# Quantised activations turned by DMA, first gate steps by 128 tokens, four spill buffers, and a new order of some side work

## The diff under test

The quantised x of tiles 1 to 7 is turned by four DMA transposes issued by SyncE; `int2` and `clip2` work in halves at steps 2 to 5. Tile 0's first three gate steps go by 128 tokens, and its magic rounding is shared by ScalarE and GpSimd. The spill goes through the four rows of `x1in[:, 0]`. In tile 7 the maxima of the last two w_down blocks are taken later, and the last output projections stand in another order. In tile 0 GpSimd does tile 2's layer norm and the weight rounding ahead of the residual bias. At the end of the gate stage, Silu of the last step waits for the gate half alone, and the maxima are merged in one reduction; the first rounding of h is done by VectorE, and the row scales follow later.

```diff
+INT2_AT, CLIP2_AT = (2, 4), (3, 5)
+SPILLS_BEFORE_TURN = 4
+        def spill_buffer(n):
+            return x1in[:, 0, n % SUBS, :]
@@ SyncE
-                for par in range(2):
-                    load_y(i, par)
+            def turn_x(t):
+                after(sp, "gate_up", t - 2)
+                for s in range(SUBS):
+                    if s % 2 == 0:
+                        after(sp, "clip2", t, s // 2)
+                    sp.dma_start_transpose(xqT[:, t % 2, :, s * P:(s + 1) * P], xq[:, s, :])\
+                      .then_inc(sem(f"xq_turned{t % 2}"), 16)
+            for t in range(TILES - 2):
+                load_y(t // 2, t % 2)
+                turn_x(t + 1)
             for t in range(SLOTS, TILES):
                 for it in range(IT):
+                    if t == SLOTS and it == SPILLS_BEFORE_TURN:
+                        turn_x(TILES - 1)
                     after(sp, "h", t, it)
...
@@ GpSimd, tile 0 and tile 7
                 if begins(t):
+                    ln1(t + 2)
+                    ln1_out(t + 2, par)
+                    w_round(t, 1)
                     res_bias(par, nth)
-                else:
-                    w_round(t, 0)
+                    return
                 if ends(t):
-                    w_round(t, 1)
                     ln2_(t - 1)
                     norm2_first()
+                    w_round(t, 0)
+                    w_round(t, 1)
                     return
...
+            for k in (1, 3):
+                after(pool, "norm2", 0, k)
+                row = x1in[:, 0, k, :]
+                pool.tensor_scalar(row, row, col(INVX), ROUND, ALU.mult, ALU.add).then_inc(sem("first_magic_pool"), 1)
@@ ScalarE, gate stage
-                        after(act, "gate_up", t, it)
+                        if last and par and it == IT - 1:
+                            act.wait_ge(sem("last_gate"), 1)
+                        else:
+                            after(act, "gate_up", t, it)
...
-                        if not (last and par) and it in (8, 9):
-                            xq_copy(t + 1, 1 - par, it - 8)
@@ VectorE, tile 7
                 inv_sum(t, 1, 0)
-                w_max(t, 0, [0, 1])
                 x1(t - 1, 0, 1)
...
                 inv_sum(t, 3, 0)
-                w_max(t, 1, [0, 1])
                 x1(t - 1, 0, 2)
...
-                w_inv(t, 0)
-                w_inv(t, 1)
                 o_trail(t, 0)
                 o_trail(t, 1)
                 pT_copy1(t, 6)
-                for k in range(SUBS):
-                    ln2_max(t - 1, k)
+                ln2_max(t - 1, 0)
+                ln2_max(t - 1, 1)
+                w_max(t, 0, [0, 1])
+                w_inv(t, 0)
+                ln2_max(t - 1, 2)
+                ln2_max(t - 1, 3)
                 ln2_run(t - 1)
                 o_trail(t, 2)
                 o_trail(t, 3)
+                w_max(t, 1, [0, 1])
+                w_inv(t, 1)
@@ VectorE, gate stage and behind it
-                        if not (last and par) and it == 4:
-                            int2(t + 1, 1 - par)
-                        if not (last and par) and it == 5:
-                            clip2(t + 1)
+                        if not (last and par) and it in INT2_AT:
+                            int2(t + 1, 1 - par, i + par, INT2_AT.index(it))
+                        if not (last and par) and it in CLIP2_AT:
+                            clip2(t + 1, CLIP2_AT.index(it))
...
+                if isinstance(t, int) and t == 0:
+                    if m:
+                        dve.wait_ge(sem("first_magic3"), m)
+                    else:
+                        dve.wait_ge(sem("scale_h"), 1)
+                        link(dve.tensor_scalar(hs[:, 0, a:b, :], hs[:, 0, a:b, :], col(INVH), ROUND, ALU.mult, ALU.add))
@@ TensorE
+            def first_gate(s, it):
+                pe.wait_ge(sem("first_xq_act"), s + 1)
+                toks = slice(s * P, (s + 1) * P)
+                for part in range(2):
+                    for k in range(KT):
+                        m = pe.matmul(ps[:, 2 * GU_BANK[it] + part, toks],
+                                      wguT[:, k, part * I + it * P:part * I + (it + 1) * P],
+                                      xqT[:, 0, k, toks], start=(k == 0), stop=(k == KT - 1))
+                if s == SUBS - 1:
+                    done(m, "gate_up")
...
-                        after(pe, "xq_copy", t - 1)
-                    for it in range(IT):
+                        landed(pe, f"xq_turned{par}", SUBS * (i + 1 if par else i))
+                    for it in range(FIRST_ITS if begins(t) else 0, IT):
...
-                        if not (last and par) and it == 7:
-                            xq_T(t + 1)
```

More of the change, by code:

```diff
@@ L464, in _ @@
               .then_inc(sem("ld_sw"), 16)
-            with sp.Fori(0, TILES // 2 - 1) as i:
-                for par in range(2):
-                    load_y(i, par)
+            def turn_x(t):
[8 more added lines that the diff above has]
+                turn_x(t + 1)
             for t in range(SLOTS, TILES):
                 for it in range(IT):
+                    if t == SLOTS and it == SPILLS_BEFORE_TURN:
+                        turn_x(TILES - 1)
                     after(sp, "h", t, it)
                     n = (t - SLOTS) * IT + it
-                    sp.dma_start(h_dram[t - SLOTS, :, it, :], hst[:, n % 2, :]).then_inc(sem(f"st_h{n % 2}"), 16)
+                    sp.dma_start(h_dram[t - SLOTS, :, it, :], spill_buffer(n)).then_inc(sem(f"st_h{n % SUBS}"), 16)
             spilled = (TILES - SLOTS) * IT
-            landed(sp, "st_h0", (spilled + 1) // 2)
-            landed(sp, "st_h1", spilled // 2)
+            for b in range(SUBS):
+                landed(sp, f"st_h{b}", (spilled + SUBS - 1 - b) // SUBS)
             for t in range(TILES - SLOTS):
@@ L799, in _ @@
                      "abs_dev")
+            w_whole(TILES - 1, 1)
             act.activation(col(SPARE_ACT), col(MAGIC), ACT.Silu)
-            act.wait_ge(sem("scale_x"), 2)
+            act.wait_ge(sem("scale_x"), 1)
             def first_magic2():
-                for k in range(SUBS):
+                for k in (0, 2):
                     after(act, "norm2", 0, k)
                     row = x1in[:, 0, k, :]
-                    done(act.activation(row, row, ACT.Identity, bias=col(MAGIC), scale=col(INVX)),
-                         "magic2" if k >= 2 else "first_magic2")
+                    act.activation(row, row, ACT.Identity, bias=col(MAGIC), scale=col(INVX))\
+                       .then_inc(sem("first_magic_act"), 1)
             def magic2(t, par, hf):
@@ L814, in magic2 @@
                 done(act.activation(rows, rows, ACT.Identity, bias=col(MAGIC), scale=col(INVX)), "magic2")
[L816 to L820, removed]
             def first_copy(s):
                 act.wait_ge(sem("first_xq_T"), s + 1)
-                src = ps[:, 4 + s, :].bitcast(BF16)[:, 0:KT * P].rearrange("p (k n) -> p k n", k=KT)
+                src = ps[:, 6 + s % 2, :].bitcast(BF16)[:, 0:KT * P].rearrange("p (k n) -> p k n", k=KT)
                 act.activation(xqT[:, 0, :, s * P:(s + 1) * P], src, ACT.Copy).then_inc(sem("first_xq_act"), 1)
             first_magic2()
-            for s in range(SUBS - 1):
+            act.wait_ge(sem("scale_x"), 2)
+            for s in range(SUBS):
                 first_copy(s)
@@ L858, in out_body @@
                     for m, (a, b) in enumerate(PIECES):
+                        if first and par == 0 and m == 0:
+                            continue
                         if last and m == 0:
@@ L861, in out_body @@
                         blk = (hs[:, par, a:b, :] if last else pick_slot(t)[:, a:b, :])
-                        done(act.activation(blk, blk, ACT.Identity, bias=col(MAGIC), scale=col(INVH)), "magic3")
+                        ins = act.activation(blk, blk, ACT.Identity, bias=col(MAGIC), scale=col(INVH))
+                        if first and par == 0:
+                            ins.then_inc(sem("first_magic3"), 1)
+                        else:
+                            done(ins, "magic3")
             pairs(act, out_body)
@@ L1083, in first_half @@
                 x_trail(1, 3)
-                for k in range(1, SUBS - 1):
+                for k in range(1, SUBS):
                     inv_sum(0, k, 1)
-                for k in range(SUBS):
-                    ln1_stats(2, 0, 2, k)
             def tile(t, par, nth2, first):
@@ L1120, in tile @@
                     if s == ("T", 3) and nth2 is not None:
+                        for k in range(SUBS if begins(t) else 0):
+                            ln1_stats(t + 2, par, nth2, k)
                         ln1_mean(t + 2)
@@ L1282, in first_round2 @@
                 for k in range(SUBS):
-                    last_k = k == SUBS - 1
-                    dve.wait_ge(sem("magic2" if k >= 2 else "first_magic2"), k % 2 + 1)
```

(112 more changed lines are left out.)

21 lines of the change are left out of this document (9 added, 12 removed).

## The computation

```python
def act_fake_quant(x, clip):          # one scale for the WHOLE tensor
    scale = sigmoid(clip) * max(abs(x)) / 127
    return clip_(round(x / scale), -128, 127) * scale

x = x + attention(layernorm(x), ctx, ctx)         # 16 heads of 32, softmax over 77 keys
y = act_fake_quant(layernorm(x))
gate = y @ weight_fake_quant(w_gate).T            # I = 1408, scale per row
up   = y @ weight_fake_quant(w_up).T
h    = act_fake_quant(silu(gate) * up)
x    = x + h @ weight_fake_quant(w_down).T
```

## Where the time went without the edit

| | us |
|---|---|
| median of 3 runs (lowest, highest) | 645.92 (644.67, 646.3) |
| profiled execution: time / span | 644.24 / 642.6 |
| TensorE matmul busy | 596.6 (93%) |
| VectorE busy | 508.7 (79%) |
| ScalarE busy | 405.8 (63%) |
| GpSimd busy | 248.6 (39%) |
| gate stage, 386 to 552 us: TensorE / VectorE / ScalarE busy | 162.85 / 138.68 / 87.24 |
| mean granted TensorE clock | 0.994 |

### Profiler output for the unedited kernel

The page is one execution under the profiler, slowest core; times in us unless marked ns, Lnnn a source line. Parts: engine busy times, 40 slices in busy tenths (PEclk is TensorE's granted clock), DMA queues, the critical chain, the costliest instruction groups (busy, mean ns, idle before and its releaser), DMA issues.

```text
span 642.6 us, 11253 instructions
## 1 busy us (share of the span) xinstructions
PE 596.6 (93%) x3608; PEld 366.4 (57%) x3608; DVE 508.7 (79%) x1029; ACT 405.8 (63%) x1111; POOL 248.6 (39%) x294
## 2 busy tenths in 40 slices
PE   6999899989999999899987979999999989999996
PEld 4756577776767777768665544444444434343442
DVE  6979498696896986968857776888988877787986
ACT  2583596777966967778777654646565544599600
POOL 4247869478586695785534910000000000000110
PEclk9999899999999999999999998999999999999999
DMA  8802413533335235133173232111101033279657
GB/s 289 313 2 86 147 53 106 140 132 87 80 132 132 83 104 141 65 89 100 67 224 107 90 100 77 60 65 67 67 0 65 0 132 147 83 289 266 113 99 183
DMA packets 35569, 73.61 MB, mean 115 GB/s; under 512 B 20019, under 2 KB 21043, under 8 KB 30272
## 3 DMA queue, kind: packets, MB, share of 16 engines
q1 hardware_dynamic: 34304, 65.42, 30.7%
q0 software_dynamic: 1216, 7.61, 6.2%
HBM read 45.83 MB, written 22.55 MB: 106 GB/s over the span
## 4 chain that ended last, share of the span: by engine, by line
PE 49%; DVE 20%; ACT 12%; DMA 7%; issue 6%; POOL 5%; DVEq 0%; ACTq 0%; SPq 0%; POOLq 0%
PE ps L1754 20%; ACT pr L684 7%; PE ps L1471 7%; PE ps L1793 6%; PE ps L1539 3%; DVE stats L949 3%; PE ps L1570 3%; DVE nmx L991 3%; DMA out<-x1in 2%; PE ps L1556 2%; PE ps L1560 2%; PE ps L1504 1%; PE ps L1783 1%; DMA wdT<-stage 1%; POOL res L565 1%
## 5 line engine op out<-in xcount | busy, mean ns | idle before, releaser
L1754 PE MATMUL ps<-xqT,wguT 128*128 128x512 bf16 x704 | 156.5, 382 | 1.5 <-DVE hst L1337 0.8
L684 ACT ACTIVATE pr<-ps,nmx 128x77 f32<-128x77 f32 x512 | 135.6, 370 | 18.9 <-DVE nmx L991 18.4
L1754 PEld LDWEIGHTS ps<-xqT,wguT 128*128 128x128 bf16 x704 | 67.8, 98 | 86.8 <-DVE hs L1337 4.0
L843 ACT ACTIVATE sg<-ps,sgu_x 128x512 f32<-128x512 f32 x88 | 60.5, 687 | 79.1 <-PE ps L1754 73.0
L625 POOL DMA_DIRECT2D out<-x1in x7 | 6.8, 976 | 246.9 <-DVE x1in L1383 246.9
L1570 PE MATMUL ps<-wo,oT 128*128 128x512 f32 x384 | 99.5, 405 | 1.9 <-DVE oT L1020 0.7
L1471 PE MATMUL ps<-xT,wq 128*128 128x512 f32 x384 | 96.0, 399 | 2.7 <-DVE qT L981 1.2
L1471 PEld LDWEIGHTS ps<-xT,wq 128*128 128x128 f32 x384 | 69.7, 188 | 23.8 <-issue 5.0
L1570 PEld LDWEIGHTS ps<-wo,oT 128*128 128x128 f32 x384 | 69.6, 189 | 19.6 <-issue 3.2
L1793 PE MATMUL ps<-wdT,wguT 128*128 128x512 bf16 x308 | 67.2, 379 | 2.4 <-DVE wguT L1376 2.4
L559 POOL TENSOR_TENSOR pr<-pr,inv 128x512 f32<-128x512 f32 x64 | 67.4, 1054 | 5.0
(11 more groups left out here) (141 smaller groups left out, 911.4 us busy)
## 6 DMA issues: line engine op xcount, KB each, us to landing
res<-x SPq DMA_DIRECT2D x8, 1024.0 KB, 5.3
out<-res SPq DMA_DIRECT2D x8, 1024.0 KB, 4.2
x1in<-out SPq DMA_DIRECT2D x8, 1024.0 KB, 4.9
xin<-x SPq DMA_DIRECT2D x7, 1024.0 KB, 6.5
out<-x1in POOLq DMA_DIRECT2D x7, 1024.0 KB, 8.1
stage<-w_gu SPq DMA_DIRECT2D x11, 512.0 KB, 3.7
h_dram<-hst SPq DMA_DIRECT2D x22, 256.0 KB, 2.0
hs<-h_dram SPq DMA_DIRECT2D x2, 2816.0 KB, 11.5
```

The source lines that it names most:

```text
L684: m = act.activation(pr[:, k, h * KEYS:(h + 1) * KEYS], src, ACT.Exp, bias=nmx[:, k, at:at + 1], scale=-1.0, **sums)
L843: done(act.activation(sg[:, n % 2, :], ps[:, 2 * GU_BANK[n], :], ACT.Silu, scale=sgu_x[:, it:it + 1]), "silu")
L1754: m = pe.matmul(ps[:, 2 * GU_BANK[n] + part, :], wguT[:, k, part * I + it * P:part * I + (it + 1) * P], xqT[:, par, k, :], start=(k == 0), ...
```

## Expected

The prediction took TensorE to set the pace where the change acts, and summed 645.9 - 11 - 1 - 3 - 1.5 = 629.4 us, range 624 to 637 us.

## Measured

The kernel now needs 2.6% less time.

The changed kernel takes 629.03 us (median of 4 runs, 626.86 to 631.53) against 646.11 us (644.67 to 647.12) for the kernel before: ratio 0.9739, 95% interval 0.9696 to 0.9781. The spans of the two profiled executions differ by 642.6 - 625.1 = 17.5 us.

| part | before | after | gained |
|---|---|---|---|
| attention, to the matmul of x's maximum | 379.87 | 376.29 | 3.58 |
| from there to the first filler behind the gate stage | 171.84 | 159.20 | 12.64 |
| from there to the end | 90.89 | 89.61 | 1.28 |

The account below looks back on a forecast made before the run.

Parts of the forecast that it names:

- The turn of x: Gate stage: DMA queue takes over TensorE's transposes and its stand before them; 14.9 us leave the path, 11 us counted.
- The ceiling: Gate stage: 7 x 1.07 us of transposes plus 7.4 us of standing for VectorE's clip, 14.9 us in all.
- The reason for the discount: Gate stage: 11 of 14.9 us counted, as VectorE's products and maxima nearly match the matmuls and PSUM bank waits should grow.
- The new transfers have time: Gate stage: clipping ends about half way through a tile of some 20 us; a DMA transpose lands 4.6 us after issue.
- the very way to a slower kernel that the forecast named: Gate stage: DMA transposes over 3 us each behind the late clip, TensorE waits about 3 us at seven tiles; about 650 us.
- The first gate steps: Tile 0, steps by 128 tokens: begin about 2 us earlier, but GpSimd's slower rounding delays the last quarter; 1 us gained.
- Tile 7: VectorE's 2.71 and 1.25 us weight waits and two 1.62 us maxima, 7.2 us, move to idle time; 3 us gained.
- The passage to the down stage: Between gate and down: earlier last Silu, one maximum fewer and first rounding on VectorE save 1.5 us.
- Tile 0: GpSimd does tile 2's layer norm before residual bias: tile 1 gains the norm earlier, first residual sum waits longer; 0 us.

## Looking back

### Why the prediction was right, and where its steps were not

Forecast were 629.4 us, 16.5 us gained; measured were 629.03 us, 17.1 us gained. The main cause is that TensorE no longer turns the quantised x: with only that put back the gate stage was 8.5 us longer and the kernel took 639.21 us. It pays only together with the earlier rounding of the first half: with that rounded late again and the turn still by DMA the kernel took 640.35 us. In the middle of the gate stage a tile takes 20.35 us before, 20.36 us with TensorE turning behind the earlier rounding, 20.34 us with DMA turning behind the late rounding, and 19.11 us with both.

The total came out closer than its terms. The forecast gave too much to the turn of x, and two things of which it knew nothing made up for that; their size was luck.

**The turn of x: 11 us forecast, 7.4 to 8.3 us measured.** The forecast added seven transposes of 1.07 us and 7.4 us of waits for the clip to a ceiling of 14.9 us, and took 3.9 us off, as waits for free PSUM banks should grow. The ceiling was mis-sized. The next matmul starts 0.9 us after the transposes do, so seven of them occupy 6.3 us, and 16 transposes a tile added as mere work made the body of the gate stage (all behind tile 0's third step) 5.0 us longer. The turn by TensorE, put back whole, made it 8.3 us longer, so all the standing is worth 3.3 us. The 7.4 us were the sum of 5.5 us of weight loads and 1.9 us of matmuls, and a weight load that waits while the matmuls before it still run costs little; 1.7 of the 1.9 us stood at the last tile, where the spill caused them. The reason for the discount did not come true either: the waits for VectorE's products, and so for a free bank, were 4.0 and 1.7 us of weight loads and 0.8 us of matmuls before, and 4.5, 0.3 and 0.6 us after.

**What made up for it: two things that the forecast did not count.** It gave the four spill buffers no term. In the kernel before, VectorE stood 2.52 us for the store of a spilled block, rounded the last tile's x late, and TensorE's transposes came 22.95 us after those of the tile before, where 20.3 is usual. Four buffers alone in the kernel before took it from 643.74 to 641.35 us. And the profiled execution of before ran its first whole gate matmuls at a granted clock of 0.79; the first 64 of them took 1.65 us longer than in that run with four buffers. How much the other executions lost there is not known. The 12.64 us gained between the matmul of x's maximum and the end of the gate stage fall into two parts. Up to the end of the third gate step of tile 0 it is 13.04 - 10.48 = 2.56 us: 1.65 us of clock and 0.9 us of the first steps. In the body it is 158.80 - 148.72 = 10.08 us: 2.7 us of the late last tile, and 7.4 us that are left for the turn. That is 0.9 us less than the 8.3 us above. In that run the first transposes came 9.73 us after the third step, against 8.76 us in the kernel before, so it stood more than the kernel before did.

**"The new transfers have time": true of the kernel as changed, and only just.** The forecast took the room from a clip that ends half way through the tile and one transfer's landing. In the kernel before, the clip ended at 421.78 us in a tile that began at 407.89 us and lasted 20.3 us, two thirds through. And the four transposes of a tile are issued one after the other, 1.28 us each. With both clips late, TensorE stood 1.0 to 1.8 us for x at each of six tiles, the very way to a slower kernel that the forecast named, at under half the 3 us that it took for it. What makes the room is that two of the four are under way before the second clip: the last one then lands 3.8 us after that clip in place of some 6.4 us, and 0.5 to 1.2 us before TensorE needs it.

**The first gate steps: 1 us forecast, 0.9 us in the trace.** Tile 0's first three steps were cut into parts of 128 tokens so that they begin earlier. From the matmul of x's maximum to the end of the third step took 13.04 us before, 11.39 us without the clock's 1.65 us, and 10.48 us after (376.29 to 386.77). No run undid this part alone. The reason given, that GpSimd is slower at rounding x and delays the last quarter, was false: its two rows took 0.70 us each, where ScalarE's took 0.80 us.

**Tile 7: 3 us forecast, 3.4 us in the trace.** The forecast's mechanism held: VectorE, which works in order, no longer stands 2.71 and 1.25 us for weights that are needed much later. The attention stage gained 3.58 us, of which 0.2 us ahead of the place of these maxima. With the maxima alone put back the kernel took 632.04 us, 3.0 us more.

**The passage to the down stage: 1.5 us forecast, 1.0 us measured.** An earlier last Silu, one maximum fewer and a first rounding on VectorE should shorten it. The time from the first filler matmul, whose result nobody reads, to the first down matmul went from 6.45 to 5.48 us. The other 0.3 us of the 1.28 us gained behind the gate stage lie in the down stage itself. Which of the three edits made it was not tried.

**Tile 0: 0 us forecast, about 0 us measured, but not by the trade described.** With layer norm ahead of the residual bias on GpSimd, the norm should come earlier and the residual sum wait longer. The same output matmuls of tile 6 start at 340.83 us before and at 340.67 us after. GpSimd finished the norm of tile 2 at 66.99 us instead of 73.59 us, and no engine waited for the late bias. The gain was lost on ScalarE, as this timeline of the changed kernel shows (ScalarE, then TensorE):

```profile
68.36 1.15 ACT L670 ACTIVATE stage<-stage,cst 128x1024 bf16<-128x1024 f32 x1 [3.01 <-POOL stage L537]
```

```profile
70.24 1.59 PE L1612 MATMUL ps<-pT,v_sb 64*128 64x512 f32 x4 [3.75 <-ACT pT L725]
```

ScalarE waits 3.01 us for the weights that GpSimd now rounds after the norm, and the copy that TensorE needs stands behind it in ScalarE's order. TensorE stands 3.75 us, where before it stood 0.63 us for such a copy and 1.91 us for the norm. That this part alone costs or gains nothing was not tried by a run of its own.

### What to carry to other kernels

Taking work from the engine that sets the pace pays nearly what the work lasts (5.0 of 6.3 us here) plus what the engine really stands for it. Do not add up the waits of matmuls and weight loads: with TensorE turning in the otherwise changed kernel they were 1.3 and 4.6 us in front of the transposes, 5.9 us together, and the standing was worth 3.3 us. Work that goes to a queue needs its input earlier than the old engine did: measure issue and landing of the whole batch against the first instruction that reads it, and split the producer so that the first transfers start before the last data is ready. When an engine works in order, look for waits for things needed only later, a weight maximum or a spill buffer; moving two such maxima and adding two such buffers gave 3.0 and 2.4 us here.

### What the hardware showed beside that

- The granted clock after a stand of TensorE was not the same in two executions of the same instructions. In tile 0 the changed kernel's profile has a stand of 3.75 us and a granted clock of 0.89 from 64 to 80 us; the kernel with TensorE turning x has the same stand (3.74 us) and this window (columns: the stretch, its length, busy time of PE, PEld, VectorE, ScalarE and GpSimd, the granted clock, DMA share and GB/s):

```profile
64.00:80.00 16.00, 12.26 (x71) 7.61 (x70) 3.33 (x5) 7.16 (x24) 13.59 (x6) 0.66 0.24 70
```

  The same output matmuls of tile 6 then start at 345.53 us instead of 340.67 us, 4.9 us later with the same instructions up to there. The Trainium skill, page "TensorE: Matmul & The Clock Gate", section "Part 1: The HAM clock gate", says that an idle TensorE drops to 1.2 GHz and a busy one is given 2.4 GHz; the granted clocks here agree, 0.50 after a stand of 3.11 us in one run. Differences of a microsecond or two between these kernels are therefore read from stretches of the traces and not from medians alone.
- GpSimd's multiply and add over 128x512 f32 took 0.70 us with one operand from a column and one constant, while its subtract and multiply with both operands from columns (the norm) took 2.08 us a row. What makes the difference was not tried. The first row of the norm in the changed kernel took 3.60 us and the other 23 about 2.07 us.
- A DMA transpose of 128x512 bf16 from SBUF to SBUF occupied SyncE's queue for 1.28 us, four of them one after the other, and landed 2.5 us after issue (median). A store of the spill behind four of them waited for all four issues: with the late rounding the transposes began at 520.02 us, the next store at 525.18 us, and VectorE stood 4.85 us for its buffer.
